# Graph attention layer on eight cores: the orders of TensorE, VectorE and ScalarE interleaved in finer steps

## The diff under test

The work on each engine is the same set of instructions; their order is another one. VectorE's and ScalarE's helpers yield after each small step, and the program takes them a step at a time: the five steps that prepare the probe vector stand between statistics and centring steps, the columns are divided into three chains with semaphores of their own (columns, inverses, weights), and ScalarE's squares and scalings of a tile stand between its copies. On TensorE the first product with the weights stands ahead of the first transposes, the mean's sums of groups 0 to 2 stand where some idle products were, those of group 4 to 6 ahead of the low part of group 1, and the 17 idle products are divided otherwise and all write to one bank. The diff is cut at the lines of dots.

```diff
+            square_steps = each(squares, [g for g in range(GROUPS) if g not in DVE_SQUARES])
+            scale_steps = each(scale)
             high(0)
-            squares(0)
-            for g in range(1, SPLIT):
-                high(g)
-                squares(g)
-                if g == SPLIT - 1:
-                    lengths(0)
-                keep_zT(g - 1)
+            some(square_steps, 4)
+            high(1)
+            some(square_steps, 3)
+            keep_zT(0)
+            high(2)
+            keep_zT(1)
+            some(square_steps, 5)
+            high(3)
+            some(square_steps, 4)
+            lengths(0)
+            keep_zT(2)
             roots(0)
             high(4)
             logarithms(0)
+            some(square_steps, 2)
             keep_zT(3)
-            squares(4)
+            some(square_steps, 2)
             high(5)
             keep_zT(4)
+            some(square_steps, 1)
             weights_of(0)
+            some(square_steps, 1)
             weights_squares()
-            squares(5)
+            some(square_steps, 2)
             high(6)
+            some(square_steps, 1)
             keep_zT(5)
-            squares(6)
+            some(scale_steps, 1)
+            some(square_steps, 1)
+            some(scale_steps, 1)
             high(7)
-            corrections(0)
+            some(square_steps, 1)
+            some(scale_steps, 1)
             keep_zT(6)
+            some(scale_steps, 1)
+            some(square_steps, 1)
+            some(scale_steps, 1)
             lengths(1)
             roots(1)
             keep_zT(7)
+            some(scale_steps, 1)
             logarithms(1)
-            corrections(1)
+            some(scale_steps, 2)
             weights_of(1)
-            corrections(2)
-            corrections(3)
-            corrections(4)
-            corrections(5)
+            some(scale_steps, 8)
             mean_column(0)
-            corrections(6)
-            corrections(7)
-            mean_row(0)
+            some(scale_steps, 5)
             squared_probes(0)
             squared_probes(1)
+            some(scale_steps, 3)
+            mean_row(0)
+            some(scale_steps, 8)
 
...
             def prepare_vector():
                 dve.wait_ge(v_made, 1)
                 dve.tensor_copy(wg_s[:, 0:1], pV)
-                step(dve.tensor_copy(probe[:, 0:1], pV))
-                step(dve.tensor_tensor(rest[0][:, :], pV, probe[:, 0:1], ALU.subtract))
-                step(dve.tensor_copy(probe[:, 1:2], rest[0][:, :]))
-                step(dve.tensor_tensor(rest[1][:, :], rest[0][:, :], probe[:, 1:2], ALU.subtract))
+                step.start(dve.tensor_copy(probe[:, 0:1], pV))
+                yield
+                step.end()
+                step.start(dve.tensor_tensor(rest[0][:, :], pV, probe[:, 0:1], ALU.subtract))
+                yield
+                step.end()
+                step.start(dve.tensor_copy(probe[:, 1:2], rest[0][:, :]))
+                yield
+                step.end()
+                step.start(dve.tensor_tensor(rest[1][:, :], rest[0][:, :], probe[:, 1:2], ALU.subtract))
+                yield
+                step.end()
                 dve.tensor_copy(probe[:, 2:3], rest[1][:, :]).then_inc(probe_ready, 1)
+                yield
                 dve.wait_ge(w2_made, 1)
                 dve.tensor_copy(W2[:, 1:F], pW2[:, 1:F])
                 dve.wait_ge(id_ready, 2)
                 dve.tensor_scalar(W2[:, 0:1], idf[:, 0:1], 1.0 / IC_SCALE, None, ALU.mult)
...
+            some(stat_steps, 1)
+            some(centre_steps, 1)
+            some(stat_steps, 1)
+            some(centre_steps, 3)
+            some(stat_steps, 2)
+            some(centre_steps, 1)
+            low(0)
+            some(centre_steps, 3)
+            some(stat_steps, 2)
+            prepare()
+            low(1)
+            some(centre_steps, 4)
+            some(stat_steps, 1)
+            some(centre_steps, 1)
+            low(2)
+            some(vector, 1)
+            some(stat_steps, 1)
+            some(centre_steps, 1)
+            some(vector, 1)
+            some(first, 1)
+            some(centre_steps, 1)
+            some(first, 1)
+            some(vector, 1)
+            some(centre_steps, 1)
+            some(vector, 1)
+            some(first, 1)
+            some(vector, 1)
+            some(stat_steps, 2)
+            some(first, 1)
+            some(centre_steps, 2)
+            some(vector, 1)
+            some(centre_steps, 1)
+            some(first, 1)
+            some(centre_steps, 1)
+            some(first, 1)
             low(3)
...
             low(6)
             some(second, 1)
+            some(mask_steps, 1)
             low(7)
             some(second, 1)
-            run(squares(7), islice(second, 2))
+            some(square_steps, 2)
+            some(mask_steps, 1)
+            some(second, 1)
+            some(square_steps, 1)
+            some(second, 1)
             corrections(0)
-            run(masks_of(1), islice(second, 0))
+            some(mask_steps, 3)
+            some(second, 1)
+            some(mask_steps, 1)
+            some(second, 1)
+            some(mask_steps, 1)
             some(second, 3)
-            third, fourth = masks_of(2), masks_of(3)
-            run(islice(third, 2), islice(second, 2))
-            some(second, 3)
-            run(third, islice(second, 2))
-            run(fourth, islice(second, 4))
+            some(mask_steps, 1)
             some(second, 2)
+            some(mask_steps, 1)
+            some(second, 1)
+            some(mask_steps, 1)
+            some(second, 1)
+            some(inverse1, 1)
+            some(mask_steps, 1)
+            some(second, 1)
+            some(inverse1, 2)
+            some(mask_steps, 1)
+            some(weight1, 1)
+            some(inverse1, 1)
+            some(weight1, 1)
             corrections(1)
-            run(masks_of(4), second)
-            for _ in second:
-                pass
-            run(masks_of(5), islice(checks, 2))
+            some(mask_steps, 2)
+            some(weight1, 1)
+            some(mask_steps, 1)
+            some(checks, 1)
+            some(weight1, 1)
+            some(mask_steps, 1)
             corrections(2)
+            some(checks, 1)
+            some(mask_steps, 3)
             corrections(3)
-            run(masks_of(6))
+            some(mask_steps, 2)
             corrections(4)
+            some(mask_steps, 5)
             corrections(5)
-            run(masks_of(7))
             corrections(6)
+            some(checks, 1)
+            some(mask_steps, 2)
+            some(checks, 2)
             corrections(7)
-            for _ in checks:
-                pass
...
@@ -924,6 +1042,8 @@
 
 
             def sum_of_all(n):
+                pe.wait_ge(c_split, part(n) + 1)
+                pe.wait_ge(iq_ready, part(n) + 1)
                 for t in range(n * GT, (n + 1) * GT):
                     for half in range(2):
                         last = pe.matmul(pMean, split[:, t, half, :], csplit[:, t, :], start=(t == 0 and half == 0),
@@ -936,84 +1056,84 @@
                     pe.wait_ge(masks_ready, t + 1)
                     neighbours(t, zhi[:, t, :], mask[:, t, :], t == 0, False)
 
-            def low_part(n, corrected):
-                pe.wait_ge(lo2_ready, corrected)
+            def low_part(n):
+                pe.wait_ge(lo2_ready, n + 1)
                 for t in range(n * GT, (n + 1) * GT):
-                    neighbours(t, zlo2[:, t, :], mask[:, t, :], False, False)
-
-            def last_low():
-                pe.wait_ge(lo2_ready, GROUPS)
-                for t in range(TILES - GT, TILES):
                     last = neighbours(t, zlo2[:, t, :], mask[:, t, :], False, t == TILES - 1)
-                last.then_inc(summed, 1)
+                return last
 
             def mean_products(turn):
                 pe.wait_ge(mcol_ready, turn + 1)
                 pe.matmul(pMW, mcol[:, :], W2[:, :], start=True, stop=True).then_inc(mW_made, 1)
 
-            def idle_products(n, spare=0):
+            def idle_products(n):
 
                 for _ in range(n):
-                    pe.matmul(bank[spare][:, :], id16[:, :], id16[:, :].unsqueeze(1).to_broadcast([P, 4, P]),
+                    pe.matmul(bank[6][:, :], id16[:, :], id16[:, :].unsqueeze(1).to_broadcast([P, 4, P]),
                               start=True, stop=True)
 
             def maximum():
                 pe.wait_ge(max_ready, 1)
                 pe.matmul(pMax, ext[:, :].to_broadcast([P, P]), idf[:, :], start=True, stop=True).then_inc(max_made, 1)
 
-            transposes(0)
             pe.wait_ge(w_in, 16)
             pe.matmul(pWa, waT_s, a2[:, 1:2], start=True, stop=True).then_inc(wa2_made, 1)
+            transposes(0)
+            idle_products(2)
             transposes(1)
             pe.wait_ge(wa2_ready, 1)
```

(199 more changed lines are left out.)

4 lines of the change are left out of this document (added).

## The program it belongs to

```python
h = maximum(layernorm(x), 0)                    # x: 4096 x 128; h goes into the layer below
logx = logmap0(h)                               # sqrt, arccosh and a norm for each row
Wx   = logx[:, 1:] @ W_gcn
h    = logmap0(proj(expmap0([0, Wx]))) @ W_att
e    = h @ a_att[:F] + (h @ a_att[F:]).T        # 4096 x 4096
att  = softmax(where(adj > 0, e, -9e15), axis=1)
emb  = proj(elu(att @ h))
out  = x + expmap0(sigmoid(logmap0(emb)))
```

## The kernel as it stood

| | before |
|---|---|
| time, median of 3 runs (lowest to highest) | 62.23 us (62.09 to 62.31) |
| span of the profiled execution, slowest core (all cores) | 59.9 us (59.1 to 59.9); its own device time was not kept |
| busy VectorE (DVE), ScalarE (ACT), TensorE (PE) | 43.9 us (73%), 42.7 us (71%), 36.2 us (60%) |
| chain that ended last, by engine | DVE 50%, PE 20%, ACT 14% |
| mean granted TensorE clock, cores 0 to 7 | 0.873 to 0.916 |

### Its profile

One profiled execution on the slowest core, in us unless ns is written; L12 is line 12 of the kernel. 1 busy time (PEld: TensorE's weight loads), 2 busy tenths in 40 slices (PEclk: granted clock), 3 DMA queues, 4 the chain that ended last, 5 costly groups with the idle time before them and its releaser, 6 DMA issues.

```text
span 59.9 us, 1129 instructions; the slowest of 8 cores (59.1 to 59.9 us)
## 1 busy us (share of the span) xinstructions
PE 36.2 (60%) x307; PEld 20.5 (34%) x307; DVE 43.9 (73%) x208; ACT 42.7 (71%) x166; POOL 13.9 (23%) x37
## 2 busy tenths in 40 slices
PE   0000556958996699998999799999969500000000
PEld 0000554942614383473473364344427400000000
DVE  0069998999999999999999999997015992119400
ACT  2605799999999999999959899970044679993000
POOL 4300299800004000000041773068000000063000
PEclk9999999999999955899999999999999965555555
DMA  0699989999999999999999992000000000000330
GB/s 0 184 199 197 296 291 310 191 167 172 161 167 169 161 167 164 172 172 164 164 183 180 150 169 55 0 0 0 5 0 0 0 0 0 0 11 0 93 102 2
DMA packets 2889, 6.92 MB, mean 116 GB/s; under 512 B 320, under 2 KB 832, under 8 KB 2880
## 3 DMA queue, kind: packets, MB, share of 16 engines
q0 software_dynamic: 1152, 4.19, 43.8%
q1 hardware_dynamic: 1584, 2.49, 15.1%
q10 hardware_dynamic: 144, 0.13, 0.7%
HBM read 10.75 MB, written 0.26 MB: 184 GB/s over the span
## 4 chain that ended last, share of the span: by engine, by line
DVE 50%; PE 20%; ACT 14%; DMA 5%; issue 3%; DVEq 0%
PE bank L923 16%; DVE sb_z L514 9%; DVE sb_arena L533 7%; DVE sb_pairs L508 6%; DVE sb_arena L658 6%; DMA sb_xs<-x 5%; DVE sb_e L775 2%; ACT sb_decay L435 2%; ACT sb_arena L309 2%; ACT sb_decay L450 2%; ACT sb_arena L297 2%; ACT sb_zT L303 2%; DVE sb_res L815 1%; PE bank L929 1%; DVE sb_zlo L663 1%
## 5 line engine op out<-in xcount | busy, mean ns | idle before, releaser
L909 PE MATMUL bank<-sb_id,sb_arena 128*128 128x128 f16 x64 | 6.8, 275 | 7.7 <-DVE sb_arena L533 7.6
L336 ACT ACTIVATE sb_zlo<-sb_arena,sb_delta 128x128 f16<-128x128 f16 x32 | 9.8, 386 | 0.2 <-DVE sb_delta L652 0.2
L658 DVE TENSOR_SCALAR sb_arena<-sb_raw,sb_whi 128x512 f16<-128x512 bf16 x32 | 9.7, 337 | 0.0
L508 DVE BATCH_NORM_STATS2 sb_pairs<-sb_xs 128x6 f32<-128x256 f32 x16 | 6.4, 421 | 3.6 <-DMA sb_xs<-x 3.6
L923 PE MATMUL bank<-sb_arena 128*128 128x512 f16 x32 | 8.4, 394 | 0.2 <-DVE sb_arena L658 0.2
L909 PEld LDWEIGHTS bank<-sb_id,sb_arena 128*128 128x128 f16 x64 | 5.3, 124 | 9.2 <-issue 6.6
L309 ACT ACTIVATE sb_arena<-sb_z 128x127 f32<-128x127 f32 x28 | 8.2, 295 | 0.0
L303 ACT ACTIVATE sb_zT<-bank 128x1024 f16<-128x1024 f16 x8 | 8.0, 1005 | 0.0
L923 PE MATMUL bank<-sb_arena,sb_zlo 128*128 128x512 f16 x32 | 7.7, 379 | 0.3 <-DVE sb_zlo L663 0.3
L514 DVE TENSOR_SCALAR sb_z<-sb_xs,sb_pairs 128x128 f32<-128x128 f32 x32 | 7.8, 281 | 0.0
L297 ACT ACTIVATE sb_arena<-sb_z 128x512 f16<-128x512 f32 x8 | 5.0, 622 | 3.1 <-DVE sb_z L514 3.1
(11 more groups left out here) (136 smaller groups left out, 66.2 us busy)
## 6 DMA issues: line engine op xcount, KB each, us to landing
sb_raw<-adj POOLq DMA_DIRECT2D x8, 512.0 KB, 17.5
sb_xs<-x SPq DMA_DIRECT2D x7, 256.0 KB, 6.2
sb_w_all<-weights SPq DMA_DIRECT2D x1, 257.0 KB, 5.3
out<-sb_res SPq DMA_DIRECT2D x2, 128.0 KB, 2.8
sb_xs<-x ACTq DMA_DIRECT2D x1, 128.0 KB, 3.0
sb_xs<-x SPq DMA_DIRECT2D x1, 128.0 KB, 2.8
```

The costliest lines, as they stand in the source:

```text
L336: last = act.activation(zlo2[:, t, :], zhi[:, t, :], ACT.Copy, scale=delta[:, t:t + 1])
L508: dve.bn_stats(pairs[:, k, :], pair(xs, k, 0)).then_inc(stats_ready, 1)
L658: dve.tensor_scalar(mask[:, t, :], raw[:, t, :], 0.0, whi[:, t:t + 1], ALU.is_gt, ALU.mult).then_inc(masks_ready, 1)
L909: last = pe.transpose(pZT[g % 2][:, n * P:(n + 1) * P], split[:, g * GT + k, half, :], id16[:, :])
```

## A guess before measuring

VectorE was taken to bound the kernel until 33.4 us, then TensorE until 44.30 us. Gains of 0.6 + 0.3 - 0.1 = 0.8 us took 62.23 us to 61.4 us, with 60.8 to 62.4 us in 8 cases of 10.

## Measured

The edit cost 2.2% of the run time.

| | before | after |
|---|---|---|
| time, median of 5 runs (lowest to highest) | 62.23 us (62.09 to 62.34) | 63.67 us (63.47 to 64.39) |
| ratio after / before, 95% interval | | 1.0218 (1.0197 to 1.0239) |
| profiled execution: its time; span of the slowest core (all cores) | span 59.9 us (59.1 to 59.9) | 63.47 us; span 61.3 us (59.8 to 61.3) |
| busy DVE, ACT, PE | 43.9, 42.7, 36.2 us | 43.7, 43.0, 35.9 us |
| mean granted TensorE clock, cores 0 to 7 | 0.873 to 0.916 | 0.818 to 0.871 |

The changed kernel is 1.44 us slower, by the medians.

A forecast was written before the change was run, and what follows sets the result against it.

The forecast's parts named there:

- First term: VectorE's small steps for the probe vector and second batch's columns, loosened: 0.9 us, taken as 0.6 us because of ScalarE.
- Second term: On TensorE, the mean's sums of three of groups 4 to 7 move ahead of the last gapless products: 0.3 us gained.
- Third term: Low parts stand earlier on TensorE and ScalarE waits for the mean before scaling on: a possible loss of 0.1 us.
- The rival, the clock: A 2 us dip to half TensorE clock falls behind 30 us, costing about 1 us and more: 62.9 us; slower 0.14.

## Looking back

### Why the prediction missed

**The main cause.** Of the 1.44 us that the changed kernel is slower, 1.05 us came from one swap: TensorE's program now begins with a product that needs the weights, ahead of the transposes of the first group. Group 0 is ready at 6.65 us; the weights' transfer ends near 8 us, and the transposes begin at 8.53 us on the slowest core. ScalarE and VectorE were busy 20.27 and 20.41 of 21 us from 7 to 28 us in the kernel before, so little behind can make it up. Shown from both sides: with this one swap undone the changed kernel took 62.62 us for 63.67 us, and its ratio to the kernel before fell from 1.0218 (1.0197 to 1.0239) to 1.0102 (1.0033 to 1.0170); with this one swap made in the kernel before it took 62.81 us for 62.25 us, a ratio of 1.0123 (1.0061 to 1.0186). With all that waits for the weights ahead of 10 us taken out of the way (the product behind the transposes of groups 0 and 1, and VectorE's read of it behind the second low part) the ratio to the kernel before was 0.9972 (0.9904 to 1.0040) instead of 1.0218. That ratio rests on the four shortest of ten executions. The median of the ten was 62.60 us, 0.45 us above the kernel before, so nothing beyond the first swap shows in the medians.

**Why the cores drift apart.** The product with the weights began at 7.31 to 8.60 us on the eight cores after the change, and at 7.37 to 8.43 us before it. Before, the accumulator was finished within 0.38 us on all cores (44.06 to 44.44 us), since the transposes stood ahead of the wait. After, ScalarE's Ln of the first lengths began 7.36 or 7.37 us behind that product on every core, so each core carried its own transfer on: 14.68 to 15.97 us for 14.08 to 14.47 us. What follows that Ln is not the same on all cores either. The slowest core lost 1.15 us ahead of it (15.48 us for 14.33 us) and 0.86 us behind it; the core whose weights came last, at 8.60 us, lost nothing more and finished at 45.42 us, ahead of the slowest with 46.33 us. The metric takes the slowest. "DMA: Bandwidth & Descriptors" of the Trainium skill, section "Latency and other measured facts", puts the latency of device memory at 0.2 us on average and 2 us at high load; the spread of 1.3 us in one execution, with the transfers 91% busy from 4 to 8 us in the trace of before, does not contradict that, but no run here tells latency from bandwidth.

**The step that failed.** The prediction took the gain to be the gaps that close. It said that the change "takes no work from the path of either engine but gaps". It never asked what the moved instructions wait for. The swap stood in the diff, and the trace of before has both numbers: the transposes start at 6.65 us, the product with the weights at 7.49 us right behind them, at about the time at which its transfer (issued at 2.1 us, 5.3 us to landing) was over. That wait of 0.8 us or more had no term in the sum; with the swap alone undone, 1.05 us came back.

**First term, VectorE's looser steps, 0.6 us.** Too large. With the weights out of the way the second weights came at 32.39 to 32.80 us, against 32.58 to 32.96 us in the kernel before: 0.2 us. By the medians of the cores, the way from ScalarE's Ln of the second lengths to the second weights did get shorter by 0.87 us (4.46 us for 5.33 us), about what the loosened steps were summed to, but that Ln came 0.66 us later (28.14 us for 27.48 us), in ScalarE's new order. In the changed kernel the fourth scaling of group 0 stands behind the zT copy of group 6, for which ScalarE sat idle 1.49 us, and VectorE waited 1.25 us for the first corrected low part. With that copy put two steps later, the way from the weights' arrival to the second weights on ScalarE was 0.5 us shorter (25.05 us for 25.6 us), though the two executions overlap core by core and the time of 63.25 us is not told apart from 63.67 us by its interval. The prediction named ScalarE as a limit and took 0.3 us off for it, where 0.66 us was lost.

**Second term, the sums out of the last stretch, 0.3 us.** The size was there: from the second weights to the finished accumulator it took 11.48 us before and 11.17 us after. The way was another in part. The mean's sums left in the last stretch took 0.18 us for 0.78 us, but the others did not get ahead of the second weights: they ran from 35.49 us, 0.33 us behind them, and took 0.66 us. What they filled is the wait for the low part of group 1 (0.33 us before), so that the stretch began 1.00 us behind the weights for 0.56 us, and 0.44 us of the 0.60 us was given back. The rest of the 0.3 us is that the large products of the stretch took 9.67 us for 9.82 us. It was gained behind a loss of 2.3 us on the slowest core (32.84 to 35.16 us).

**Third term, a new wait of 0.1 us.** It did not show: TensorE's products waited for nothing from 35.2 us to the end of the accumulator.

**The rival, the clock.** The prediction named it with 62.9 us, for a fall that moves behind 30 us. No fall did so in the profiled execution of the changed kernel: they lay between 14 and 28 us. The clock is a part of the loss, and its share is not measured. Between 20 and 24 us the clock was granted at 0.52 on the slowest core (0.64 before) and between 24 and 28 us at 0.63 (0.94 before), half speed for most of it (1.2 GHz of 2.4), and all eight cores had a fall for two before. What TensorE did ahead of it: it waited 1.35 us from 12.2 us on for the probe vector and 1.74 us from 17.6 us on for a zT copy, the second in a place where four idle products had stood. But putting those four back there, with all else changed, gave 63.24 to 64.52 us, no clear gain; with the transposes put first as well it gave 62.59 to 64.06 us, against 62.24 to 63.16 us without. In one execution of that kernel the sums ended at 43.68 us on a core at full clock and at 45.51 us on one whose clock was 0.57 between 28 and 32 us. The weights' arrival makes 0.26 us of this and the fall 1.57 us; a third core, whose clock fell between 22 and 27 us, lost 1.35 us. "TensorE: Matmul & The Clock Gate" of the Trainium skill, section "What's actually happening", says that what watches the engine's activity runs freely, so that the same kernel sees the change of clock at another place from run to run; two cores of one program that fell at different times agree with it, though their weights came at different times too. With the weights out of the way the time still lay anywhere from 61.49 to 63.06 us in ten executions; that the clock does this is likely, but one execution alone was traced.

**What stays open.** The 0.5 us that remains over the kernel before once the first swap is undone. Whether the two other waits for the weights (VectorE's read, and the transposes of group 1 behind idle products) cost anything: moving VectorE's read besides the first swap changed nothing that could be measured (63.10 us for 62.62 us), as the transposes of group 1 still began 1.2 us behind the weights' product. With both taken out the median was 62.60 us. TensorE's order of before, beside the new orders of the other two, still took 63.19 us; how much of that is VectorE's wait for the weights and how much those orders themselves is not divided up. The eighteenth idle product, and one bank for all of them, were not tried alone. And no placing of the idle products was found that holds the clock on all cores.

### What to carry to other kernels

Read a reordering by its waits, not by its work: for each instruction that moves forward in an engine's order, look up when its operands arrive, and set that beside the time at which the work it overtakes was ready. A wait for a transfer at the head of an engine's program is paid by all behind it that has no slack, and on eight cores one late transfer is enough to pay it. Idle products are placed for one timing of their neighbours; when the neighbours move, look at the granted clock of every core, not at one, and at how long products of one shape take.

### What the runs showed of the hardware

The same transfer, issued at 2.1 us, let its first reader start between 7.31 and 8.60 us on the eight cores of one execution. In the changed kernel with the transposes first and four idle products moved, a fall of TensorE's clock to half between 28 and 32 us cost 1.57 us at the end of the sums. One between 20 and 24 us cost the kernel before nothing to be seen: its sums ended at 44.20 and 44.32 us on the two cores that had it and at 44.06 to 44.44 us on the six that had not.

The granted clock does not show every slow stretch. In the kernel with TensorE's old order it reads 1.00 on a core on which, at 22.62 us, eight transposes took 1.03 us, for 0.62 us on another core. And in the kernel before, all cores read 1.00 up to 20 us, while eight transposes took 1.01 to 1.06 us up to 15 us and 0.61 us at 18 us on most cores.
